# x moved into the tiles' own rows, and the experts' rstd on ScalarE: a four-layer hybrid model on one core

## The edit

`move_x` writes x straight into columns 128 to 255 of `kept`, an array that holds the whole 257-number row of each of the 32 tiles; y is written into its columns 0 to 127, the token numbers into column 256 once per phase, and the scatter reads from there. The copy of x on ACT, the token copy on DVE in every unit and the four row buffers with their waits are gone. The loops of the attention are written in another order, with some operations one turn later. The two pairs of spread buffers, set to zero by GpSimd once at the program's start, are now set in each feed-forward phase, by DVE and ACT; the attention's buffers are released, so that the experts' buffers take their place. The experts' 1/sqrt(variance + eps) is made by ACT as exp(-0.5 ln(variance + eps)) instead of by POOL with an addition and a power.

```diff
@@ ffn_attention
+    dest = stays("dest", [P, UNITS * CT], I32)
-    x = F["x"]
+    kept = F["kept"]
+    x = kept[:, :, D:2 * D]
-    qx, ptx = F["q_spread"], F["probs_spread"]
-    row, = each("row", [P, CT, ROW], F32, ROWS_HELD)
+    qx, = each("q_spread", [P, 16, 4, 16])
+    ptx, = each("probs_spread", [P, CT, 4, P])
...
     def tensor(pe):
-        for n in range(UNITS + 5):
+        for n in range(UNITS + 6):
             if 0 <= n - 5 < UNITS:
                 u = n - 5
                 pe.wait_ge(s_y, u + 1)
                 for t in range(CT):
-                    last = nc.tensor.transpose(yT_ps[:, P * t:P * t + P], row[u % 4][:, t, 0:D], C["ident"])
+                    last = nc.tensor.transpose(yT_ps[:, P * t:P * t + P], kept[:, u * CT + t, 0:D], C["ident"])
                 last.then_inc(s_yTt, 1)
+            if 0 <= n - 4 < UNITS:
+                u = n - 4
+                pe.wait_ge(s_oT, u + 1)
...
+            if 0 <= n - 1 < UNITS:
+                u = n - 1
+                pe.wait_ge(s_hT, u + 1)
+                nc.tensor.matmul(q_ps, wq, hT[u % 2][:, :], start=True, stop=True).then_inc(s_q, 1)
+            if 0 <= n - 6 < UNITS and (n - 6) % 2:
+                u = n - 6
+                pe.wait_ge(s_oh, u // 2 + 1)
...
-            if 0 <= n - 3 < UNITS:
-                u = n - 3
-                pe.wait_ge(s_oT, u + 1)
...
-            if n < UNITS:
-                u = n
-                pe.wait_ge(s_hT, u + 1)
-                nc.tensor.matmul(q_ps, wq, hT[u % 2][:, :], start=True, stop=True).then_inc(s_q, 1)
-            if 0 <= n - 5 < UNITS and (n - 5) % 2:
-                u = n - 5
-                pe.wait_ge(s_oh, u // 2 + 1)
...
     def scalar(act):
         act.preload_act_table_set(EXP_LN)
-        for n in range(UNITS + 5):
+        for j in range(2):
+            A(ptx[j][:, :, :, :].rearrange("p c k e -> p (c k e)").rearrange("p (a b) -> p a b", b=256),
+              C["ones"].unsqueeze(1).to_broadcast([P, 4, 256]), ACT.Copy, scale=0.0)
+        act.wait_ge(s_small, 1)
+        for n in range(UNITS + 4):
+            ... probs_spread (n - 3), q_spread (n - 1), ex (n - 2), oT (n - 3), then as before hT, kT
...
-                A(row[u % 4][:, :, D:2 * D], x[:, u * CT:u * CT + CT, :], ACT.Copy).then_inc(s_xc, 1)
...
-            ... probs_spread (n - 2), q_spread (n), oT (n - 2), ex (n - 1), after hT, kT, row, v, yT
...
     def gpsimd(pool):
+            ... hb (n - 3), now first in the turn
-                pool.wait_ge(s_xc, u + 1)
                 for t in range(CT):
-                    at = u % 2 * CT + t
-                    last = G_.indirect_dma_start(F["scratch_rows"], bass.IndirectOffsetOnAxis(ap=dest[u // 2 % 2][:, at:at + 1], axis=0),
-                                                 row[u % 4][:, t, :], None)
-                    last.then_inc(s_scat[u % 4], 16)
+                    at = u * CT + t
+                    last = G_.indirect_dma_start(F["scratch_rows"], bass.IndirectOffsetOnAxis(ap=dest[:, at:at + 1], axis=0),
+                                                 kept[:, u * CT + t, :], None)
+                    last.then_inc(s_scat, 16)
-            ... hb (n - 2), last in the turn
...
     def vector(dve):
         V = nc.vector
+        for j in range(2):
+            V.memset(qx[j][:, :, :, :], 0.0)
+        V.tensor_copy(kept[:, :, 2 * D], C["token"])
...
-            if 0 <= n - 5 < UNITS:
-                u = n - 5
-                if u >= 4:
-                    dve.wait_ge(s_scat[u % 4], 16 * CT * (u // 4))
-                V.tensor_copy(row[u % 4][:, :, 2 * D:ROW], C["token"][:, u * CT:u * CT + CT].unsqueeze(2)).then_inc(s_tok, 1)
...
@@ ffn_experts, gpsimd
-        def rstd(n):
-            k, w = n % 2, WIDTH[n]
-            pool.wait_ge(s_mv, n + 1)
-            nc.gpsimd.tensor_scalar(ve[k][:, 0:w], mv[k][:, 0:w, 1], EPS, None, ALU.add).then_inc(s_ve, 1)
-            pool.wait_ge(s_ve, n + 1)
-            nc.gpsimd.tensor_tensor(rst[k][:, 0:w], ve[k][:, 0:w], C["neg_half"][:, 0:w], ALU.pow).then_inc(s_rst, 1)
...
@@ ffn_experts, scalar
+        def rstd(n):
+            k, w = n % 2, WIDTH[n]
+            act.wait_ge(s_mv, n + 1)
+            nc.scalar.activation(ve[k][:, 0:w], mv[k][:, 0:w, 1], ACT.Ln, bias=C["eps"]).then_inc(s_ve, 1)
+            act.wait_ge(s_ve, n + 1)
+            nc.scalar.activation(rst[k][:, 0:w], ve[k][:, 0:w], ACT.Exp, scale=-0.5).then_inc(s_rst, 1)
...
+                    if n > 0 and j == 2:
+                        rstd(n - 1)
...
+        rstd(TURNS - 2)
+        rstd(TURNS - 1)
...
@@ move_x
-    eng.dma_start(F["x"][s::SEQ, :, :], x_dram[s].rearrange("(g b) d -> b g d", b=P // SEQ)).then_inc(F["x_moved"], 16)
+    eng.dma_start(F["kept"][s::SEQ, :, D:2 * D], x_dram[s].rearrange("(g b) d -> b g d", b=P // SEQ)).then_inc(F["x_moved"], 16)
@@ start_of_program
-        @block.gpsimd
-        def _(pool):
-            for j in range(2):
-                nc.gpsimd.memset(F["q_spread"][j][:, :, :, :], 0.0)
-                nc.gpsimd.memset(F["probs_spread"][j][:, :, :, :], 0.0)
```

More of the change, by code:

```diff
@@ L95, in const_array @@
     put("block_rows", row(P * np.arange(BLOCKS)))
+    put("eps", np.full((P, 1), EPS))
     put("token", (p[:, None] % SEQ) * L + 8 * np.arange(SEQ * L // P)[None, :] + p[:, None] // SEQ)
@@ L470, in _, with ffn_attention @@
                     V.tensor_tensor(og[u % 2][:, :, :], o_all, gg[u % 2][:, :, :], ALU.mult).then_inc(s_og, 1)
-def ffn_attention(nc, C, F, ctx, sem, ps, tag, moved, s_tables):
+def ffn_attention(nc, C, F, ctx, held, sem, ps, tag, moved, s_tables):
     UNITS, CT = 16, 2
@@ L477, in ffn_attention @@
     TILES_AT_ONCE = AT_ONCE * CT
-    ROWS_HELD = 4
     SCALE = 32.0 ** -0.5
-    sb = lambda name, shape, dt=F32: ctx.enter_context(nc.sbuf_tensor(tag + name, shape, dt))
+    stays = lambda name, shape, dt=F32: ctx.enter_context(nc.sbuf_tensor(tag + name, shape, dt))
+    dest = stays("dest", [P, UNITS * CT], I32)
+    sb = lambda name, shape, dt=F32: held.enter_context(nc.sbuf_tensor(tag + name, shape, dt))
     each = lambda names, shape, dt=F32, count=2: ([sb(f"{name}{j}", shape, dt) for j in range(count)]
                                                   for name in names.split())
-    x = F["x"]
+    kept = F["kept"]
+    x = kept[:, :, D:2 * D]
     wq, wk, wv, wo, wg, bq, bk, bv, bo, g1, be1 = (F["weights"][k] for k in (
@@ L498, in ffn_attention @@
     oh16, = each("oh16", [P, TILES_AT_ONCE, EXPERTS], BF16)
-    dest, = each("dest", [P, TILES_AT_ONCE], I32)
     base, = each("base", [P, EXPERTS + 1])
@@ L514, in ffn_attention @@
         "mask_product", "scores", "scores_max", "scores_less_max", "scores_exp", "exp_sums", "exp_sums_inverse", "probs", "probsT_psum", "probsT_spread"))
[L515 to L521, removed]
+    s_pv, s_oT, s_mha, s_r, s_st, s_rst, s_rg, s_y, s_yTt, s_yT = (sem(k) for k in (
+        "pv_product", "oT_copied", "mha_product", "r_ready", "r_stats", "r_rstd", "r_scaled", "y_ready", "yT_psum", "yT_copied"))
+    s_lg, s_lmx, s_eq, s_ei, s_em, s_oh, s_rank, s_rk, s_bs, s_rsel = (sem(k) for k in (
+        "logits", "logits_max", "logits_at_max", "experts_at_max", "expert_chosen", "one_hot", "ranks", "ranks_in_region", "base_moved", "rank_chosen"))
+    s_dest, s_xst, s_sve, s_rst_sums, s_ve = (sem(k) for k in (
+        "dest_ready", "x_sums", "x_variance", "r_sums", "r_variance"))
+    s_scat = sem("scattered")
     def all_scattered(eng):
-        for k in range(ROWS_HELD):
-            eng.wait_ge(s_scat[k], 16 * CT * UNITS // ROWS_HELD)
+        eng.wait_ge(s_scat, 16 * CT * UNITS)
     def tensor(pe):
         pe.wait_ge(s_small, 1)
-        for n in range(UNITS + 5):
+        for n in range(UNITS + 6):
             if 0 <= n - 5 < UNITS:
@@ L533, in tensor @@
                 for t in range(CT):
-                    last = nc.tensor.transpose(yT_ps[:, P * t:P * t + P], row[u % 4][:, t, 0:D], C["ident"])
+                    last = nc.tensor.transpose(yT_ps[:, P * t:P * t + P], kept[:, u * CT + t, 0:D], C["ident"])
                 last.then_inc(s_yTt, 1)
+            if 0 <= n - 4 < UNITS:
+                u = n - 4
+                pe.wait_ge(s_oT, u + 1)
+                for t in range(CT):
+                    last = nc.tensor.matmul(mha_ps[:, P * t:P * t + P], oT[u % 2][:, t, :], wo, start=True, stop=True)
+                last.then_inc(s_mha, 1)
+            if 0 <= n - 1 < UNITS:
[5 more added lines that the diff above has]
+                pe.wait_ge(s_oh, u // 2 + 1)
+                nc.tensor.matmul(rank_ps[:, 0:8 * TILES_AT_ONCE], strict16[:, :], oh16[u // 2 % 2][:, :, :], start=True, stop=False, skip_group_check=True)
+                for t in range(TILES_AT_ONCE):
+                    for later in range(t + 1, TILES_AT_ONCE + 1):
+                        last = nc.tensor.matmul(rank_ps[:, 8 * later:8 * later + 8], ones16[:, :], oh16[u // 2 % 2][:, t, :], start=False,
```

(136 more changed lines are left out.)

5 lines of the change are left out of this document (removed).

## The computation

```python
def _ffn_ref(x):                       # x: (S, B, 128)
    y = _layer_norm(x + _mha(x), g1, be1)        # 4 heads of 32
    return _layer_norm(y + _moe(y), g2, be2)
def _moe(x):                           # 8 experts, each row goes to one of them
    idx = argmax(x @ Wg.T)
    for e in range(8):
        out += (idx == e) * (relu(x @ W1[e] + b1[e]) @ W2[e] + b2[e])
...
x = x + _ffn_ref(_layernorm(x))
```

## Where the time went without the edit

| what | value |
|---|---|
| time, median of 3 (lowest, highest) | 826.41 us (820.57, 827.61) |
| profiled execution: its time, its span | 823.68 us, 821.8 us |
| TensorE busy, weight loads | 656.9 us (80%), 575.3 us (70%) |
| VectorE (DVE), ScalarE (ACT), GpSimd (POOL) busy | 579.2 us (70%), 543.9 us (66%), 474.9 us (58%) |
| share of the chain that ended last: PE, DVE, POOL, issue, ACT, DMA | 24%, 8%, 7%, 5%, 4%, 2% |

### Profiler output for the unedited kernel

One profiled execution on the slowest core, in us unless ns is written; L12 is line 12 of the kernel. 1 busy time (PEld: TensorE's weight loads), 2 busy tenths in 40 slices (PEclk: granted clock), 3 DMA queues, 4 the chain that ended last, 5 costly groups with the idle time before them and its releaser, 6 DMA issues.

```text
span 821.8 us, 16980 instructions
## 1 busy us (share of the span) xinstructions
PE 656.9 (80%) x5124; PEld 575.3 (70%) x5124; DVE 579.2 (70%) x2038; ACT 543.9 (66%) x1429; POOL 474.9 (58%) x700
## 2 busy tenths in 40 slices
PE   3999999749999669993057888897389998589990
PEld 2788888648888539993046767786378887389980
DVE  2999888238888745775178899896259898437871
ACT  2787876249889537661267888897379898267740
POOL 4467665334677623778356777755235786507774
PEclk9999999679899779997588999999789999599995
DMA  8900101100011156641300000011100111366610
GB/s 277 285 21 28 39 27 40 38 20 2 28 41 52 52 164 180 185 120 39 109 1 2 20 27 27 28 36 30 45 1 9 45 40 53 103 179 175 184 50 29
DMA packets 51479, 58.12 MB, mean 71 GB/s; under 512 B 5472, under 2 KB 42080, under 8 KB 51264
## 3 DMA queue, kind: packets, MB, share of 16 engines
q1 hardware_dynamic: 45104, 42.33, 18.0%
q0 software_dynamic: 5568, 13.54, 4.7%
q10 hardware_dynamic: 720, 1.18, 0.4%
HBM read 39.30 MB, written 19.83 MB: 72 GB/s over the span
## 4 chain that ended last, share of the span: by engine, by line
PE 24%; DVE 8%; POOL 7%; issue 5%; ACT 4%; DMA 2%; SPq 0%; POOLq 0%; DVEq 0%; ACTq 0%
PE ffn_ps L977 4%; PE ffn_ps L1003 4%; PE ffn_ps L547 3%; PE ffn_ps L598 1%; PE ffn_ps L593 1%; PE ffn_ps L574 1%; PE ffn_ps L568 1%; PE rk_ps L1285 1%; ACT rk_h L1403 1%; DVE rk_Q L1560 1%; PE rk_ps L1265 1%; POOL rk_rs L1467 1%; PE rk_ps L1266 1%; PE ffn_ps L576 1%; POOL out_dram L961 1%
## 5 line engine op out<-in xcount | busy, mean ns | idle before, releaser
L1040 ACT ACTIVATE ffn_exp_hh<-ffn_ps,ffn_exp_wst 128x128 f32<-128x128 f32 x312 | 83.1, 413 | 41.7 <-PE ffn_ps L977 39.5
L977 PE MATMUL ffn_ps<-ffn_exp_yT,ffn_exp_wst 128*128 128x128 f32 x624 | 75.0, 280 | 4.5 <-ACT ffn_exp_yT L1046 4.5
L977 PEld LDWEIGHTS ffn_ps<-ffn_exp_yT,ffn_exp_wst 128*128 128x128 f32 x624 | 73.0, 196 | 5.4 <-ACT ffn_exp_yT L1046 5.4
L674 POOL DMA_INDIRECT scratch_rows<-ffn_att_row,ffn_att_dest x64 | 65.3, 1020 | 18.0 <-issue 15.0
L1003 PE MATMUL ffn_ps<-ffn_w,ffn_exp_hh 128*128 x624 | 73.1, 275 | 0.1
L1003 PEld LDWEIGHTS ffn_ps<-ffn_w,ffn_exp_hh 128*128 128x128 f32 x624 | 71.2, 192 | 0.4 <-issue 0.4
L643 ACT ACTIVATE ffn_q_spread<-ffn_ps,ffn_weights 32x256 f32<-32x256 f32 x128 | 59.7, 466 | 4.5 <-PE ffn_ps L598 2.6
L547 PE MATMUL ffn_ps<-ffn_att_kT,ffn_q_spread 128*128 128x32 f32 x512 | 60.0, 271 | 0.0
L547 PEld LDWEIGHTS ffn_ps<-ffn_att_kT,ffn_q_spread 128*128 128x128 f32 x512 | 59.7, 192 | 0.4 <-ACT ffn_att_kT L620 0.4
L636 ACT ACTIVATE ffn_probs_spread<-ffn_ps 32x256 f32<-32x256 f32 x128 | 47.8, 374 | 5.7 <-PE ffn_ps L540 4.5
L961 POOL DMA_INDIRECT x_rows<-ffn_exp_z,ffn_exp_to x39 | 40.7, 1044 | 16.6 <-issue 8.6
(11 more groups left out here) (264 smaller groups left out, 2150.0 us busy)
## 6 DMA issues: line engine op xcount, KB each, us to landing
ffn_exp_wst<-in_w1b_dram SPq DMA_DIRECT2D x34, 322.0 KB, 3.4
ffn_exp_row<-scratch_rows SPq DMA_DIRECT2D x74, 128.5 KB, 2.1
ffn_x<-x SPq DMA_DIRECT2D x32, 128.0 KB
ffn_w1b<-in_w1b_dram SPq DMA_DIRECT2D x1, 2576.0 KB, 17.6
scratch_rows<-in_pads_dram SPq DMA_DIRECT2D x2, 1028.0 KB, 21.5
gla_x<-in_x_dram SPq DMA_DIRECT2D x16, 128.0 KB, 4.3
ffn_w<-in_w_dram SPq DMA_DIRECT2D x1, 2048.0 KB, 10.0
x<-gla_x SPq DMA_DIRECT2D x16, 128.0 KB, 2.8
```

The source lines that it names most:

```text
L674: last = G_.indirect_dma_start(F["scratch_rows"], bass.IndirectOffsetOnAxis(ap=dest[u // 2 % 2][:, at:at + 1], axis=0), row[u % 4][:, t, : ...
L977: last = nc.tensor.matmul(hh_ps[j][:, P * f:P * f + P], wst[n % STAGES][j][:, P * f:P * f + P], yT[:, j, :], start=True, stop=True)
L1040: last = nc.scalar.activation(hh[k][:, j, f, :], hh_ps[j][:, P * f:P * f + P], ACT.Relu, bias=w[j][:, DF + f:DF + f + 1])
```

## On the chip

| | before | changed |
|---|---|---|
| time, median of 4 runs each (lowest, highest) | 827.01 us (820.57, 830.98) | 816.0 us (813.79, 818.23) |
| profiled execution: time, span | 823.68 us, 821.8 us | 815.72 us, 813.9 us |
| busy PE, DVE, ACT, POOL | 656.9, 579.2, 543.9, 474.9 us | 649.2, 577.4, 548.1, 438.7 us |

A forecast was written before the change was run, and what follows sets the result against it. With the copies gone from nearly full ACT and DVE, TensorE was to bound the attention units. 826.4 - 10.5 (copies) - 3 (earlier start) + 3 (memsets, token copy) - 2.4 (experts' rstd) = 813.5 us, between 804 and 823.

The forecast's parts named there:

- the largest, 10.5 us for the removed copies: Attention units: without ACT's x copy and DVE's token copy, 6.0 falls to 5.65 us, 10.5 us over two phases.
- two others that were set at zero or too low: Attention loops' new order, given nothing; and the experts' addition and power leaving POOL, given 2.4 us in all.
- what the forecast gave TensorE as its bound: Attention unit: TensorE becomes the bound; weight loads alone need 5.3 us, with pipelining gaps 5.6 to 5.7 us.
- the new order is mostly a rotation, so it gives nothing: Attention loops: the new order of the queues is mostly a rotation of the same cycle, so it was given nothing.
- the experts' rstd leaves GpSimd, 1.2 us a phase: End of the experts: POOL's addition and power leave the row of stores, 1.2 us a phase, 2.4 in all.
- The program's first statistics were to begin 3 us earlier: Program start: GpSimd's four memsets hold the first load of x; without them the program starts 3 us earlier.
- The memsets and the token copy ahead of DVE's first statistics: Start of each phase: two memsets and a token copy cost 1 to 2 us each phase, 3 us in all.
- The strongest danger named: Attention: rotated order makes a queue wait on an engine half a unit behind; unit 6.3 us, 834 us; slower over 1%: 0.08.

## Afterwards

### Why the prediction was right on the time and wrong on its cause

**The time.** 813.5 us with a range of 804 to 823 was forecast; 816.0 was measured, 11.0 us below the kernel before by the medians, 9.7 by the ratio 0.9883. The gain has two sources: the experts' 1/sqrt (rstd) on ACT, 5.6 us, and the new order of the attention's loops, about 7.9 us by difference; the later starts of the two attentions take 3.9 us back. The direction and the size of the forecast held, but the terms of its sum did not: the largest, 10.5 us for the removed copies, was empty, and two others that were set at zero or too low took its place. That the total came out near is luck.

**The step that failed: a unit of the attention would fall from 6.0 to 5.65 us because ACT and DVE lose 0.6 us of copies (10.5 us in all).** The copies gave nothing. With x moved into its rows, all else as changed and only the old order of the queues kept, two units (a unit is two tiles of 128 tokens) took 12.05 us, exactly as before. That kernel took 823.6 us against 825.9, by the ratio 1.7 us less, about what its rstd on ACT gives (5.6) less what its later starts cost (3.9), with nothing over for the copies. The forecast took busy times for limits: ACT busy 18.8 us of 20, so 0.43 us less must show. But a unit was set by a trip that goes round between the engines: the transposes of the probabilities on TensorE, ACT's copies of them (1.54 us) and of q (1.90), the copy of the attention's output and the exponential (0.8), DVE's sums and scaling, and back to TensorE, 5.93 us. The removed copy of x was done by ACT while DVE and TensorE had their part of the trip. Its time turned into a longer wait of ACT. Leaving out another copy of the same place and size in the changed kernel, that of v, 0.39 us, confirmed this: two units stayed at 12.00 us. Taking 0.95 us out of the trip itself, two of the four copies of q in each unit, brought two units to 11.20 us and the kernel to 801.3. A unit of 5.60 us with TensorE busy 60.00 of 60 us is about what the forecast gave TensorE as its bound, 5.6 to 5.7; the bound was put at about the right size, but the removed copies were not what held the kernel above it.

**The step that failed the other way: the new order is mostly a rotation, so it gives nothing.** It is 0.96% or about 7.9 us, the difference between the ratios with the old order and with the new; by the intervals of the two that is 4 to 12 us, so that it is the larger part of the gain is likely and not certain. Only some 0.7 us of it is pace, 12.00 for 12.05 us. Most goes with stretches of the attention in which the granted TensorE clock drops to 1.2 GHz and a unit takes 6.8 to 7.9 us. Three profiles with the old order (the kernel before, the same with only the rstd on ACT, and x in its rows) show four such units each, two with the new order (the changed kernel, and the same without the v copy) two each. From the first statistics to the last scatter the two attentions together take 242.3, 245.8 and 246.4 us with the old order, 238.9 and 239.0 with the new: 3.4 us less in the changed kernel than in the kernel before, 7.5 less than with x in its rows and the old order. Windows of the same ten microseconds of the first attention, the kernel before, then the changed one (PE, PEld, DVE, ACT, POOL busy, then the granted clock):

```profile
205.00:215.00 10.00, 10.00 (x78) 8.95 (x77) 7.23 (x32) 6.90 (x20) 4.96 (x7) 0.71 0.04 15
```

```profile
205.00:215.00 10.00, 9.85 (x103) 8.95 (x102) 9.02 (x43) 9.29 (x24) 7.86 (x13) 1.00 0.08 29
```

TensorE gets 78 products done in the one and 103 in the other. Two pieces of the order were needed. With the exponential on ACT put back behind the copy of the output, two units took 11.9 us, but seven units took 6.8 to 7.6 us and the kernel 822.9 us. With TensorE's transposes of y put back behind the product of q, no unit was that long, but they joined the trip, two units took 12.52 us, and the kernel 821.1. The rotated loops of DVE and GpSimd were not tried by themselves.

**The step whose size was off: the experts' rstd leaves GpSimd, 1.2 us a phase.** The mechanism was right. Alone it measured 5.6 us, 820.35 against 825.93, and 2.9 and 2.7 us from the experts' first product to the last store. The forecast counted only the last addition and power. The power before them held the queue as well: the first of the last seven stores began 81.06 us behind the experts' first product, against 79.69 with the rstd on ACT, 1.4 us late, and the last power added 1.3 us between them. ACT paid 363 and 205 ns for its two operations, in turns in which it waited some 1.8 us for TensorE anyway. They brought no table load: the trace has one ACT_TABLE_LOAD of 1.28 us in each of the two phases, at the start, and none among the experts. The Trainium skill, "ScalarE: Activation LUTs", section "Table sets: the hidden batching unit", says that one set holds both the exponential and the logarithm; the trace agrees.

**The steps that held, or nearly.** The program's first statistics were to begin 3 us earlier; in the changed kernel's profile they began 2.3 us earlier, but in five further kernels with the same start 0.2 to 2.8 us (at 10.33 to 7.70 us, before at 10.50), so this term was put too high. The memsets and the token copy ahead of DVE's first statistics cost 1.9 and 2.0 us, 3 were forecast for both and 3.9 measured. The strongest danger named, a rotated order in which a queue waits for an engine behind it and a unit takes 6.3 us, at 834 us in all, did not come: a unit of the whole new order takes 6.00.

**The sum by the runs.** The rstd gives 5.6 us and the order 7.9; the starts of the two attentions cost 3.9; the removed copies give nothing. That is 9.6 us, beside the 9.7 of the ratio. The fit is closer than its terms: the order's alone is uncertain by 4 us, and the program's start, which gave 0.2 to 2.8 us in the profiles, is not in it.

What stays open: why the clock falls in one order and not in the other. The runs show that it goes with the order and count its cost; no run takes the clock by itself, and the counts of long units are from one profile of each kernel. The granted clock of every timed execution points the same way: over the whole program it averages 0.895 in ten executions with x in its rows and the old order and 0.904 in four of the changed kernel, 0.894 in ten with the copy of the output ahead of the exponential and 0.908 in ten with y's transposes back. Within the ten of the old order the time goes with it, from 827.44 us at 0.886 to 817.98 at 0.909.

### What to carry to other kernels

Where four engines all show nine tenths busy, look for the trip that goes round between them and add up its pieces; in this kernel work taken from an engine beside that trip turned into a wait, though the engine looked busy 18.8 us of 20. Before counting on such a gain, take the piece out of each place, in it and beside it, and see which moves the pace. At the end of a phase, look at whether the engine that issues the stores is late already: here the operations in its queue then cost 2.7 to 2.9 us a phase, where 1.2 were counted.

### What the hardware showed that was not expected

- The granted clock falls within attentions in which TensorE shows hardly any idle time: with the copy of the output ahead of the exponential TensorE was busy 8.83 of the 9 us ahead of a fall (218 to 227 us), and at 1.00. A busy TensorE is not what sets it off by itself either: with two q copies left out it showed 60.00 of 60 us busy (185 to 245 us) at 1.00 throughout, though the clock fell once in that kernel's second attention, and the changed kernel's experts run at 20.00 of 20 (730 to 750 us) and 1.00.
- The start of the program: with the same code and the first loads of x and of the weights issued at 1.53 to 1.54 us, the GLA's weights were there at 7.14 us in the profile of the changed kernel, at 6.67 with the v copy left out, and at 9.19 with the old order. Three microseconds of earlier issue gave 0.2 to 2.8 us at the first statistics, over six kernels.
- A DVE memset of 128x1024 numbers takes 0.91 us, nearly as long as on GpSimd (0.95 us).
